# A fused layer of 64 images: inverse norms, VectorE order and one normalisation of every fourth image

### Which function is being tuned?

```python
h = concat([patches(x) @ W_embed + b_embed + pos_embed, txt], axis=1)   # 64 x 273 x 256
xn = layernorm(h)
q, k, v = xn @ Wq.T, xn @ Wk.T, xn @ Wv.T
y = softmax(q @ k.T) @ v + xn
h = h + y / norm(y)                                  # norm over the 256 values of a token
z = layernorm(h)
h = h + (silu(z @ wg.T) * (z @ wu.T)) @ wd.T         # hidden 768, integer weights / 127
```

### Which lines change?

For a fourth image the inverse norm is split in two: one of the two tiles' columns, taken by GpSimd before it makes the low parts of hidden chunks 2 and 3, and one of the shared rows' column behind them, with a semaphore of its own. VectorE adds the attended shared rows before it splits the second transposed x, and does the two tiles' additions of y / norm ahead of `gates(5)` and `ups(5)`; the shared rows' addition stays behind these. The normalisation of the next quad's shared rows moves from GpSimd to ScalarE. In every odd slot, ScalarE takes `tanhs(4)` before the squares of the second tile, and VectorE splits both halves of the projected x before `fills(1)`.

```diff
--- before.py
+++ after.py
@@ -296,6 +296,7 @@
         squared = sem("squared")
         squared_rem = sem("squared_rem")
         rnorm_done = sem("rnorm_done")
+        rnorm_rem_done = sem("rnorm_rem_done")
         h2_done = sem("h2_done")
         h2_rem_done = sem("h2_rem_done")
         gate_done = sem("gate_done")
@@ -487,10 +488,7 @@
                 nc.gpsimd.tensor_scalar(xn[par][:, t, :], h[par][:, t, :], rstd[0][:, t:t + 1],
                                         shift[0][:, t:t + 1], ALU.mult, ALU.add).then_inc(normed[0], 1)
 
-            def normalise_x_rem(uses_before):
-                if uses_before is not None:
-                    pool.wait_ge(transposed, uses_before)
-                    pool.sem_inc(pool_passed, 1)
+            def normalise_x_rem():
                 nc.gpsimd.tensor_scalar(xn_next[:, :], h_next[:, :], rstd[0][0:RROWS, T:T + 1],
                                         shift[0][0:RROWS, T:T + 1], ALU.mult, ALU.add).then_inc(normed_rem[0], 1)
 
@@ -520,13 +518,15 @@
                 nc.gpsimd.tensor_copy(u_rem[:, :, :, REM * j:REM * (j + 1)], uT[:, :, :, MAIN:tokens].bitcast(F32)
                                       ).then_inc(u_rem_set, 1)
 
-            def inverse_norm(n, rem, quad):
-                a = cols(rem)
+            def inverse_norm(n):
+                a = cols(False)
                 pool.wait_ge(squared, T * n + T)
-                if rem:
-                    pool.sem_inc(pool_passed, 1)
-                    pool.wait_ge(squared_rem, quad + 1)
                 nc.gpsimd.tensor_tensor(rnorm[:, a], ssq[:, a], neg_half[:, a], ALU.pow).then_inc(rnorm_done, 1)
+
+            def inverse_norm_rem(quad):
+                a = slice(T, T + 1)
+                pool.wait_ge(squared_rem, quad + 1)
+                nc.gpsimd.tensor_tensor(rnorm[:, a], ssq[:, a], neg_half[:, a], ALU.pow).then_inc(rnorm_rem_done, 1)
 
             def hid_lo(m, m_par, c, ff_cols):
                 pool.wait_ge(hid_hi, HC * m + c + 1)
@@ -536,7 +536,7 @@
             inverse_std_and_shift(0, 0, True, 0)
             for t in range(T):
                 normalise_x(0, t)
-            normalise_x_rem(None)
+            normalise_x_rem()
             for t in range(T):
                 x_lo(0, 0, t)
             x_rem_lo(0)
@@ -556,18 +556,16 @@
                     inverse_std_and_shift(0, n + 1, s.last_j, s.quad + 1)
                     for t in range(T):
                         normalise_x(s.m_par, t)
-                    if s.last_j:
-                        normalise_x_rem(s.start)
                 low(1)
                 if not s.last_j:
                     low(2)
                 gather_u_rem(n, s.j)
+                inverse_norm(n)
                 if s.last_j:
                     low(2)
-                    low(3)
-                inverse_norm(n, s.last_j, s.quad)
-                if not s.last_j:
-                    low(3)
+                low(3)
+                if s.last_j:
+                    inverse_norm_rem(s.quad)
                 low(4)
                 low(5)
                 inverse_std_and_shift(1, n, s.last_j, s.quad)
@@ -597,7 +595,7 @@
                 low(1)
                 low(2)
                 gather_u_rem(n, s.j)
-                inverse_norm(n, False, 0)
+                inverse_norm(n)
                 low(3)
                 low(4)
                 low(5)
@@ -1078,6 +1076,12 @@
                 act.wait_ge(shifted[1], n + 1)
                 nc.scalar.activation(z_rem[:, :], h2_rem, ACT.Identity, bias=shift[1][0:RROWS, T:T + 1],
                                      scale=rstd[1][0:RROWS, T:T + 1]).then_inc(normed_rem[1], 1)
+
+            def normalise_x_rem(n, uses_before):
+                act.wait_ge(transposed, uses_before)
+                act.wait_ge(shifted[0], n + 1)
+                nc.scalar.activation(xn_next[:, :], h_next[:, :], ACT.Identity, bias=shift[0][0:RROWS, T:T + 1],
+                                     scale=rstd[0][0:RROWS, T:T + 1]).then_inc(normed_rem[0], 1)
 
             def x_part(n, par, t):
                 if t == 0:
@@ -1171,10 +1175,12 @@
                 high(2)
                 if s.refill:
                     fill_hi(0, s.use("fill0"), s.bank("fill0"))
+                if s.ahead and s.last_j:
+                    normalise_x_rem(n + 1, s.start)
                 squares(n, 0)
                 high(3)
+                tanhs(4)
                 squares(n, 1)
-                tanhs(4)
                 if s.ahead:
                     for f in range(DC):
                         x_tokens_hi(f, s.next_j, s.use(f"x{f}"), s.bank(f"x{f}"))
@@ -1330,7 +1336,8 @@
                 nc.vector.scalar_tensor_tensor(h2[par][:, t, :], y[:, t, :], rnorm[:, t:t + 1],
                                                h[par][:, t, :], ALU.mult, ALU.add).then_inc(h2_done, 1)
 
-            def add_normed_rem():
+            def add_normed_rem(quad):
+                dve.wait_ge(rnorm_rem_done, quad + 1)
                 nc.vector.scalar_tensor_tensor(h2_rem, y_rem, rnorm[0:RROWS, T:T + 1], h_rem[:, :],
                                                ALU.mult, ALU.add).then_inc(h2_rem_done, 1)
 
@@ -1496,25 +1503,26 @@
                 if s.ahead:
                     x_tokens_lo(0, s.next_j, s.next_quad, s.his("x0"), s.bank("x0"))
                 ups(4)
+                if s.last_j:
+                    add_attended_rem(s.quad, n)
                 if s.ahead:
                     x_tokens_lo(1, s.next_j, s.next_quad, s.his("x1"), s.bank("x1"))
                 if s.last_j:
-                    add_attended_rem(s.quad, n)
+                    add_normed(n, s.par, 0)
+                    add_normed(n, s.par, 1)
                 gates(5)
                 if s.last_j:
                     ups(5)
-                add_normed(n, s.par, 0)
-                if not s.last_j:
+                    add_normed_rem(s.quad)
+                else:
+                    add_normed(n, s.par, 0)
                     ups(5)
-                add_normed(n, s.par, 1)
-                if s.last_j:
-                    add_normed_rem()
+                    add_normed(n, s.par, 1)
                 h2_statistics(n, s.par, s.last_j, s.quad)
                 if s.ahead:
-                    projection_lo(n + 1, 0)
+                    for f in range(DC):
+                        projection_lo(n + 1, f)
                 fills(1)
-                if s.ahead:
-                    projection_lo(n + 1, 1)
                 fills(2)
                 if s.ff:
                     finish(m, s.m_par, 16 * (k - 1))
```

### What did one profiled run look like?

One profiled execution on the slowest core, in us unless ns is written; L12 is line 12 of the kernel. 1 busy time (PEld: TensorE's weight loads), 2 busy tenths in 40 slices (PEclk: granted clock), 3 DMA queues, 4 the chain that ended last, 5 costly groups with the idle time before them and its releaser, 6 DMA issues.

```text
span 1620.5 us, 40257 instructions
## 1 busy us (share of the span) xinstructions
PE 1543.9 (95%) x11985; PEld 1508.1 (93%) x11985; DVE 1149.8 (71%) x3048; ACT 953.3 (59%) x2733; POOL 791.7 (49%) x1572
## 2 busy tenths in 40 slices
PE   5699999999999999999999999999999999999996
PEld 4599999999999999999999999999999999999986
DVE  3677777776777777677777777777676777767774
ACT  3465665665566566565666566566556656656552
POOL 1244545554544554544554455555454465454453
PEclk9899999999999999999999999999999999999998
DMA  6110212110121211112111021211012121111000
GB/s 168 44 42 16 59 47 57 50 46 26 36 60 48 56 45 33 42 40 60 48 48 48 15 57 47 57 47 50 25 37 60 48 56 46 31 44 42 29 19 15
DMA packets 44159, 74.78 MB, mean 46 GB/s; under 512 B 7060, under 2 KB 41176, under 8 KB 41432
## 3 DMA queue, kind: packets, MB, share of 16 engines
q1 hardware_dynamic: 44120, 74.28, 17.5%
HBM read 47.85 MB, written 17.89 MB: 41 GB/s over the span
## 4 chain that ended last, share of the span: by engine, by line
PE 77%; DVE 10%; issue 5%; ACT 4%; POOL 3%; DMA 1%; DVEq 0%; POOLq 0%; ACTq 0%; SPq 0%
PE attention L619 12%; PE attention L620 11%; PE attention L621 11%; PE feed_forward L757 10%; PE feed_forward L758 9%; PE transposing L624 8%; PE feed_forward L789 5%; PE feed_forward L792 5%; PE transposing L643 3%; DVE h_mid L1330 2%; DVE bn L1339 1%; DVE feed_forward_parts L1387 1%; POOL hid_T_lo L533 1%; ACT z_norm L1069 1%; PE attention L735 1%
## 5 line engine op out<-in xcount | busy, mean ns | idle before, releaser
L533 POOL TENSOR_TENSOR hid_T_lo<-feed_forward_parts,hid_T_hi 128x256 fp32r<-128x256 f32 (+1 forms) x384 | 296.9, 780 | 101.9 <-ACT hid_T_hi L1019 97.7
L1387 DVE SCALAR_TENSOR_TENSOR feed_forward_parts<-feed_forward_parts,feed_forward 128x256 f32<-128x256 f32 (+1 forms) x378 | 163.6, 433 | 93.5 <-ACT feed_forward_parts L1101 89.8
L1396 DVE TENSOR_TENSOR feed_forward_parts<-feed_forward_parts,feed_forward 128x256 f32<-128x256 f32 (+1 forms) x378 | 162.1, 429 | 91.6 <-PE feed_forward L758 79.9
L757 PE MATMUL feed_forward<-z_T_hi,w_up_T_hi 128*128 128x256 f32 (+1 forms) x756 | 221.1, 311 | 3.6 <-DVE feed_forward_parts L1387 3.5
L472 POOL TENSOR_TENSOR minus_mean<-mean_var,minus_one 128x2 f32<-128x2 f32 (+1 forms) x128 | 24.9, 194 | 387.2 <-DVE mean_var L1349 319.8
L757 PE MATMUL feed_forward<-z_T_hi,w_gate_T_hi 128*128 128x256 f32 (+1 forms) x756 | 213.8, 301 | 0.0
L789 PE MATMUL feed_forward<-w_down_T_hi,hid_T_hi 128*128 128x256 f32 (+1 forms) x846 | 207.9, 286 | 1.7 <-POOL hid_T_lo L533 1.7
L792 PE MATMUL feed_forward<-w_down_T_hi,hid_T_lo 128*128 128x256 f32 (+1 forms) x846 | 205.0, 282 | 0.0
L758 PE MATMUL feed_forward<-z_T_lo,w_up_T_hi 128*128 128x256 f32 (+1 forms) x756 | 203.8, 288 | 0.0
L758 PE MATMUL feed_forward<-z_T_lo,w_gate_T_hi 128*128 128x256 f32 (+1 forms) x756 | 203.5, 288 | 0.0
L1019 ACT ACTIVATE hid_T_hi<-feed_forward_parts 128x256 fp32r<-128x256 f32 (+1 forms) x384 | 164.5, 428 | 60.0 <-DVE feed_forward_parts L1396 59.9
(11 more groups left out here) (181 smaller groups left out, 4867.8 us busy)
## 6 DMA issues: line engine op xcount, KB each, us to landing
raw_pixels<-in_x SPq DMA_DIRECT2D x32, 1176.0 KB
out_h<-result SPq DMA_DIRECT2D x64, 256.0 KB, 2.1
x_rem_stacked<-x_split_rem_hi SPq DMA_DIRECT2D x128, 32.0 KB, 1.9
h<-in_txt SPq DMA_DIRECT2D x64, 60.0 KB, 1.8
x_rem_stacked<-x_split_rem_lo SPq DMA_DIRECT2D x64, 32.0 KB, 2.3
h_rem_next<-in_txt SPq DMA_DIRECT2D x64, 17.0 KB
result<-x_norm_rem_next SPq DMA_DIRECT2D x16, 68.0 KB
h_rem<-h_rem_next SPq DMA_DIRECT2D x16, 68.0 KB
```

The source lines that it names most:

```text
L533: nc.gpsimd.tensor_tensor(hidT[1][:, c, 0:ff_cols], hid[HID(m_par, c)][:, 0:ff_cols], hidT[0][:, c, 0:ff_cols].bitcast(F32), ALU.subtract) ...
L757: nc.tensor.matmul(dst, weights[0], right[0], start=start, stop=False)
L1387: nc.vector.scalar_tensor_tensor(ga[c % 2][:, 0:ff_cols], th[c % 2][:, 0:ff_cols], 1.0, (bank or fb[(2 * c) % 3])[:, 0:ff_cols], ALU.add, ...
L1396: nc.vector.tensor_tensor(hid[HID(m_par, c)][:, 0:ff_cols], ga[c % 2][:, 0:ff_cols], (bank or fb[(2 * c + 1) % 3])[:, 0:ff_cols], ALU.mult ...
```

### How long did it take before?

| | |
|---|---|
| time, median of 3 runs | 1622.75 us (1620.81 to 1623.58) |
| the profiled execution's own time | 1622.32 us |
| its span | 1620.5 us |
| TensorE matmul busy | 1543.9 us, 95% of the span |
| VectorE busy | 1149.8 us, 71% |
| ScalarE busy | 953.3 us, 59% |
| GpSimd busy | 791.7 us, 49% |
| mean granted TensorE clock | 0.988 of full speed |

### What did the forecast say?

TensorE, busy 95% of the span, was taken to set the end, standing still after fourth images. 1622.75 - 13.5 (fourth images) - 3.5 (second images) = 1605.75, about 1606 us; range 1601 to 1613 us.

### Did it help?

Run time went down by 1.5%.

| | before | after |
|---|---|---|
| median | 1622.41 us (4 runs, 1620.81 to 1623.58) | 1598.3 us (4 runs, 1594.42 to 1598.42) |
| ratio to before | | 0.9846, 95% interval 0.9829 to 0.9863 |
| span of the profiled execution | 1620.5 us | 1592.6 us |

What follows compares the result with a forecast made beforehand.

Steps and rivals of the forecast that it cites:

- the gain in each fourth image: TensorE's wait between a fourth image's slot and the next: 0.9 us a slot saved, 13.5 us in 15.
- the tanh: Second images' slots: tanh ahead of a square removes up(5)'s wait for a gated chunk, 3.5 us in 15 times.
- let z limit what is kept: After fourth images: z, ready at 636.89 us, comes only 0.7 to 1.1 us sooner; its transposes become the next wait.
- Gates(5) then starts up to 0.9 us later than now: VectorE, fourth image: additions of 1.70 us moved ahead delay gates(5) up to 0.9 us; net gain 0.7 to 1.1 us.
- The price of the wait for the projected x: TensorE's scores after a fourth image wait for projected x's low part: 1.24 us each, 18.6 us in 15 slots.
- The last hidden chunk would hold the down product: Its low part comes later on GpSimd and may hold TensorE's down product for 0.1 to 0.6 us.
- The way to a slower kernel: Additions delay the last hidden chunk; down product waits about 1.5 us in 15 slots: about 1627 us; slower, chance 0.04.
- The chain starts at the late inverse norm: Fourth image: the norm starts at 629.44 us, held for the shared rows' squares, ends at 630.30; the additions follow.
- The patch split ahead of the second x split: On VectorE before the last split of projected x: it leaves the chain, another 0.58 us.
- Moving the shared rows' normalisation to ScalarE: Shared rows' normalisation moved to idle ScalarE: gives little, no size stated.

Runs made afterwards that it cites:

- the core alone: The kernel before with only a fourth image's inverse norm split in two and the two tiles' additions put ahead of gates(5): 1596.07 us, ratio 0.985.

### Why was the prediction too careful?

The forecast was 1606 us, 1601 to 1613; the kernel took 1598.3 us. The direction, the place and the mechanism were right, two terms of the sum were mis-sized (the gain in each fourth image and the tanh), and smaller claims were wrong.

**The main cause of the outcome.** After every fourth image TensorE stood still because VectorE finished the splits of the next projected x, and GpSimd the next z, too late. In the kernel before, VectorE stood idle for 0.84 us ahead of `gates(5)`, and did the two tiles' additions of y / norm behind `gates(5)` and `ups(5)`, its two products for the last hidden chunk; there GpSimd's subtractions for two hidden low parts (`hid_T_lo`) ran beside the additions, which took 1.70 us. In the new order the additions fill that idle time, between two pairs of `hid_T_lo`, and take 0.86 us. All behind them comes sooner: the statistics start 20.88 us behind the slot's first score matmul, not 22.44 us, and z is ready 1.54 us sooner. z is what TensorE waits for last: its transposes start 0.05 to 0.13 us behind the end of z in all 15 of these slots, before and after. The fourth image's slot shrank from 25.11 to 23.63 us, 22.2 us in 15 slots. With the norm in two parts and the additions ahead of `gates(5)` alone, and nothing else of the change, the kernel took 1596.07 us, the whole gain.

**The gain kept in each fourth image, forecast at 0.9 us: wrong, 1.48 us.** The forecast let z limit what is kept, and that was right; what failed is how much sooner z comes, 1.54 us where 0.7 to 1.1 us had been forecast. The step that failed is "Gates(5) then starts up to 0.9 us later than now, so 0.7 to 1.1 of the 1.70 us is a net gain". It took the additions' 1.70 us along to their new place. But 1.70 us was the price of running beside GpSimd's `hid_T_lo`: with two of these operations cut to 8 columns and nothing moved, the additions took 0.88 us and the kernel 1609.03 us. In the new place they fit into VectorE's idle time, and `gates(5)` started 0.15 us sooner, not 0.9 us later.

**The price of the wait for the projected x, taken as 1.24 us: too low.** The list of waits counts from the modelled end of the last matmul. By the starts of the matmuls, the crossing up to the second score cost 1.50 us more than flowing work, 22.5 us in 15 slots and not 18.6 us. Behind the scores TensorE lost another 0.24 us to z, which the list does not show; 0.27 us of that kind is left in each of these slots now.

**The last hidden chunk would hold the down product for 0.1 to 0.6 us: wrong.** TensorE's wait for `hid_T_lo` at the down product is 1.7 us in the whole run, before and after, and the low part of the last chunk ended 0.23 us sooner in the slot, not later. The way to a slower kernel, at 1627 us, was this same wait at 1.5 us a slot, and it did not come.

**The chain starts at the late inverse norm: wrong as said.** With the norm in two parts and the additions left behind `ups(5)`, the additions began at the same point of the slot (20.43 us into it, 20.42 us before). The norm had not held them; `ups(5)` ahead of them on VectorE had. That kernel took 1617.13 us, 5 us less than before, because the shorter norm lets one `hid_T_lo` end sooner: the two additions took 0.97 us, and the shared rows' addition 0.96 us for 0.47. In the change itself the split lets the additions go first: they start 18.69 us into the slot, and the norm of all three columns ended only at 20.25 us before.

**The patch split ahead of the second x split, 0.58 us: right that it stood in the chain, but worth nothing by itself.** With that order alone the kernel took 1622.4 us against 1622.01 us; TensorE's wait for the split fell from 18.6 to 11.2 us and its wait for z rose from 2.1 to 12.2 us. That z was the next limit was a point of the forecast, and it held here.

**The tanh moved ahead in the second images, 3.5 us: wrong in size, about 1.2 us.** `up(5)`, TensorE's matmuls for the last hidden chunk, did start 0.39 us sooner in those slots, but the projection behind it waits for the low part of the transposed x, and only 0.07 us of the lead was left there. TensorE's waits for `x_T` rose from 3.9 us in 3 times to 9.6 us in 32, in the slots of second and fourth images. The tanh was not run by itself; the only other part of the change in those slots, the order of the splits, left them as long as they were (22.91 us for 22.92 us).

**Moving the shared rows' normalisation to ScalarE gives little: right as far as it shows.** In the fourth image's slot the transposes of x start 0.30 us sooner, and the projection behind them only 0.1 us sooner. This move was not run by itself.

What stays open: the core alone and the whole change differ by 2 us in the medians, within the spread of their runs (1595.04 to 1600.08 and 1594.42 to 1598.42), so whether the other parts cost anything is not settled. No run had slow additions in the new place, so how much of the gain is the idle time that they fill and how much is their shorter duration is known from one side only: the shorter duration by itself, with nothing moved, gave 13.0 us.

### What carries over to other kernels?

A duration read from the trace is the price of an instruction in its present company: before it is moved, look at what runs beside it, and at the same instruction elsewhere in the trace (here 0.47 us at its shortest and 0.98 us at its longest). An operation for which no engine waits can still cost the kernel time, by slowing another engine's work on the chain: two such operations cut short gave 13.0 us. Where two results are late together, as the x splits and z are here, bringing forward the one that the list of waits names can be worth nothing: the splits alone gained nothing, as z still came last. To see which one comes last, compare the start of each consumer with the end of what it reads; a steady distance, here 0.13 us from z to its transposes in the median of every kernel, shows it even where the list of waits has no row.

### What did the runs show of the hardware?

- One VectorE addition of 128x256 float32 values, both tensors in SBUF, takes 0.47 us alone, and in fourth images' slots of the kernel before 0.82 and 0.96 us beside a GpSimd subtraction that reads SBUF. The additions of 128 tiles in the kernel before run from 472 to 976 ns, median 808 ns; after, from 468 to 972 ns, median 537 ns. In the kernel before, 109 of its 144 additions of y / norm (128 of tiles, 16 of shared rows) start while a `hid_T_lo` runs; 94 of them take 0.53 to 0.98 us, and each of these ends 0.28 to 0.29 us behind the end of that `hid_T_lo`, wherever it started.
- Either side can be the one that loses. GpSimd's norm of one column took 0.56 us with no addition beside it and 1.04 us beside the additions in the kernel after, which kept their 0.47 us each. A low part of 128x8, in the kernel where two are cut short, took 0.20 us in front of the first addition and 0.33 us beside the second. On the Trainium skill: "SBUF — State Buffer", section "Who interferes with whom", puts this down to one shared pair of ports that the instruction that comes first holds to its end; these durations agree with that, and none of the runs looks at the ports themselves.
- A stop of TensorE of 1.24 us by the list of waits cost 1.50 us of flowing work; one of 0.24 to 0.27 us, in front of the z transposes, is hardly in the list at all.
